# An attention and expert layer on one core: scattering the tokens pick by pick, and one shared chunk in front instead of two

## What was changed

`EARLY` falls from 2 to 1: one shared chunk in front, three in the close (18 blocks). `counts()` moves ahead of `down(1)`. POOL takes three blocks of `hidden` instead of four. The scatter is split by pick: pick 0 (16 DMAs) in the front; picks 1, 2 and 3 in the routed block, ahead of the splits of experts 2, 3 and 4; the waits every eight DMAs stay. The front now prepares experts 0 and 1. `load` reads from a new table how many picks the tile's expert can hold (min(expert, 3) + 1) and waits until so many are scattered. The shared result of the one early chunk stays in PSUM banks 5 to 7, its first tile in `raw`, until the routed loop is over, and is added then. In the close, tables by block (`SUMS`, `MOMENTS`, `MEANS`, `NORMS`, `POWERS`) set the order; sums of later tiles may stand ahead of their shared result.

```diff
-EARLY = NCH - 2
+EARLY = 1
+def scatter_pick(pool, k, xs, acc, slots, s_scat, s_ready):
+
+    for n in range(NT):
+        pool.indirect_dma_start(xs[:, :], bass.IndirectOffsetOnAxis(ap=slots[:, n, k:k + 1], axis=0),
+                                acc[:, n, :], None, bounds_check=MAXT * P - 1,
+                                oob_is_err=False).then_inc(s_scat[k], 16)
+        if n % DRAIN == DRAIN - 1:
+            pool.wait_ge(s_scat[k], 16 * (n + 1))
+    pool.nop().then_inc(s_ready, 1)
+
...
-    POOL_BLOCKS = 4
+    POOL_BLOCKS = 3
-    PIECES = 3 * QUARTERS
+    PIECES = 4 * QUARTERS
...
-            return (seq_slot(0), seq_slot(1), 0)[i // QUARTERS], quarter(i % QUARTERS)
+            return (seq_slot(0), seq_slot(1), 0, 1)[i // QUARTERS], quarter(i % QUARTERS)
...
-                for c in range(NCH):
-                    sp.wait_ge(s_scat[c], 16 * TPC * PICK)
+                sp.wait_ge(s_scat[0], 16 * NT)
                 sp.dma_start(x[:, :], xs[P:2 * P, :]).then_inc(x_in, 16)
...
+                        if c == 0 and q == 2:
+                            counts()
                         down(c, q - 1)
-                        if c == 0 and q == 3:
-                            counts()
...
-                            if done < PIECES:
+                            if done < 3 * QUARTERS:
                                 piece_high(done)
                                 done += 1
+                act.wait_ge(s_y, 1)
+                act.copy(raw[:, 0, :], b_y[0][:, :])
+                act.wait_ge(s_y, TPC)
+                while done < PIECES:
+                    piece_high(done)
+                    done += 1
...
-                for n in range(NT):
-                    for k in range(PICK):
-                        pool.indirect_dma_start(xs[:, :], bass.IndirectOffsetOnAxis(ap=slots[:, n, k:k + 1], axis=0),
-                                                acc[:, n, :], None, bounds_check=MAXT * P - 1,
-                                                oob_is_err=False).then_inc(s_scat[n // TPC], 16)
-                    if n % 2:
-                        pool.wait_ge(s_scat[n // TPC], 16 * PICK * (n % TPC + 1))
-                for c in range(NCH):
-                    pool.wait_ge(s_scat[c], 16 * TPC * PICK)
+                scatter_pick(pool, 0, xs, acc, slots, s_scat, s_ready)
...
                 dve.tensor_copy(slots[:, :, :], slot4[:, :, :]).then_inc(s_slots, 1)
-                for i in range(2 * QUARTERS, PIECES):
-                    piece_low(i)
...
+                    then(dve.tensor_scalar(texp[:, :], texp[:, :], float(PICK - 1), 1.0, ALU.min, ALU.add))
+                    then(dve.tensor_copy(needs[:, :], texp[:, :]))
+                for m in range(POOL_BLOCKS, NB):
                     hidden(dve, m)
-                    if more:
-                        x_low(c + 1, 0)
-                        x_low(c + 1, 1)
                     hidden_low(dve, m)
-                    if more:
-                        x_low(c + 1, 2)
-                        x_low(c + 1, 3)
-                    if c and q == 0:
-                        add_shared(c - 1)
-                    if c == 1 and q == 0:
+                    if m == POOL_BLOCKS:
+                        first_tiles()
+                        piece_low(2 * QUARTERS)
+                        piece_low(2 * QUARTERS + 1)
+                    if m == POOL_BLOCKS + 1:
+                        piece_low(2 * QUARTERS + 2)
+                        piece_low(2 * QUARTERS + 3)
                         shares()
-                    if c == 1 and q in (1, 2):
-                        weights((2 * q - 2, 2 * q - 1))
-                    if c == 1 and q == 3:
-                        first_tiles()
-                add_shared(EARLY - 1)
-
-
-def routed_and_close(nc, t, bank, acc, ident, xs, ys, tile_expert, first_tile, x, x_in, slots, pick_w, mv, rstd, neghalf,
-                     stats, whi, wlo, staged, s_piece, sb, sem):
+                weights(range(PICK))
+                for i in range(3 * QUARTERS, PIECES):
+                    piece_low(i)
...
+    SUMS = {1: (0,), 2: (1,), 3: (2, 3), 4: (4,), 5: (5,), 6: (6, 7), 7: (8,), 8: (9,), 9: (10,), 10: (11,), 12: (12,),
+            13: (13,), 14: (14,), 15: (15,)}
+    MOMENTS = {1: (0,), 2: (1,), 3: (2, 3), 6: (4, 5), 7: (6, 7), 12: (8,), 13: (9,), 14: (10,), 15: (11,)}
+    MEANS = {3: (0,), 4: (1,), 5: (2,), 6: (3,), 8: (4, 5), 9: (6,), 10: (7,), 13: (8,), 14: (9,), 15: (10,), 16: (11,)}
+    NORMS = {4: (0,), 5: (1,), 6: (2,), 7: (3,), 9: (4, 5), 10: (6,), 11: (7,), 14: (8,), 15: (9,), 16: (10,), 17: (11,)}
+    POWERS = {3: (0,), 4: (1,), 5: (2,), 6: (3,), 9: (4,), 10: (5,), 11: (6,), 12: (7,), 15: tuple(range(8, NT))}
...
-                pool.memset(spare[:, :], 0.0).then_inc(s_w, QUARTERS)
-                for f in range(1, SHARED + 1):
+                pool.memset(spare[:, :], 0.0).then_inc(s_w, 2 * QUARTERS)
+                for f in range(2, SHARED + 1):
+                    if f - 1 < PICK:
+                        scatter_pick(pool, f - 1, xs, acc, slots, s_scat, s_ready)
                     if f >= RING:
                         free_at = first_of(pool, f - RING + 1)
                         pool.wait_ge(s_dn, free_at)
                         pool.tensor_tensor(spare[:, 0:1], spare[:, 1:2], spare[:, 1:2], ALU.add)
...
                     gather(n)
-                    if n >= LAG:
-                        power(n - LAG)
-                for n in range(NT - LAG, NT):
-                    power(n)
+                    for i in POWERS.get(n, ()):
+                        power(i)
...
                     pe.wait_ge(c_hlo, m + 1)
                     if m == 0:
                         pe.wait_ge(s_y, end)
+                        pe.wait_ge(s_early, TPC)
...
                 def load(g):
 
                     r = act.snap(g * P)
+                    picks = act.value_load(needs[0:1, bass.ds(g, 1)], min_val=1, max_val=PICK)
+                    act.wait_ge(s_ready, picks)
                     act.dma_start(x[:, :], xs[bass.ds(r, P), :]).then_inc(x_in, 16)
...
+                    for n in NORMS.get(m, ()):
+                        normed(n)
+                for n in range(NT - TPC, NT):
+                    normed(n)
...
+                def summed_first(n):
+                    at = next(m for m, tiles in SUMS.items() if n in tiles)
+                    return n >= LATE and at < ((n - LATE) // TPC + 1) * NB
+
                 def late_add(i):
                     dve.wait_ge(c_y, i + 1)
+                    if summed_first(LATE + i):
+                        dve.wait_ge(s_sum, PICK * (LATE + i + 1))
...
                 def picks(n):
-                    if LATE <= n < NT - TPC:
+                    if n < LATE:
+                        dve.wait_ge(s_early, TPC)
+                    elif not summed_first(n):
                         dve.wait_ge(c_added, n - LATE + 1)
...
                 def moments(n):
-                    if n < NT - TPC:
-                        dve.wait_ge(s_sum, PICK * (n + 1))
-                    else:
-                        dve.wait_ge(c_added, n - LATE + 1)
+                    dve.wait_ge(s_sum, PICK * (n + 1))
+                    wait_for(dve, c_added, n - LATE + 1)
...
+                dve.wait_ge(s_ready, PICK)
+                for n in (1, 2, 3, 0):
+                    dve.tensor_tensor(acc[:, n, :], acc[:, n, :], raw[:, 0, :] if n == 0 else b_y[n][:, :],
+                                      ALU.add).then_inc(s_early, 1)
                 for k in range(KC):
                     late_x_low(0, k)
-                for n in range(NT):
-                    for m in block_after(n):
-                        late_block(m)
-                    picks(n)
-                    if n < NT - TPC:
+                for m in range(LCH * NB):
+                    late_block(m)
+                    for n in SUMS.get(m, ()):
+                        picks(n)
+                    for n in MOMENTS.get(m, ()):
                         moments(n)
-                        if n >= LAG:
-                            less_mean(n - LAG)
-                left = NT - TPC - LAG
+                    for n in MEANS.get(m, ()):
+                        less_mean(n)
                 for n in range(NT - TPC, NT):
-                    dve.wait_ge(s_sum, PICK * (n + 1))
                     late_add(n - LATE)
                     moments(n)
-                    less_mean(left)
-                    left += 1
-                for n in range(left, NT):
+                for n in range(NT - TPC, NT):
                     less_mean(n)
```

96 lines of the change are left out of this document (39 added, 57 removed).

## What the kernel has to compute

```python
scores = sigmoid(xf @ gate_w.T); biased = scores + expert_bias
# 16 experts in 4 groups; the 2 groups with the highest member stay
_, idx = top_k(masked, 4)
w = take(scores, idx); w = w / sum(w)
h = silu(einsum('td,edh->teh', xf, w1)) * einsum('td,edh->teh', xf, w3)
y = einsum('teh,ehd,te->td', h, w2, cw)
z = silu(xf @ sw1) * (xf @ sw3) @ sw2
x = layernorm(x + y + z)
```

## Where the time went without the edit

| | us |
|---|---|
| median of 3 runs | 2260.56 (2259.26 to 2261.16) |
| the profiled execution | 2261.06 |
| its span | 2259.2 |
| PE busy in the span | 2135.0 (95%) |
| DVE, ACT, POOL busy | 1444.7, 1187.5, 1372.4 |

### Its profile

The page is one execution under the profiler, slowest core; times in us unless marked ns, Lnnn a source line. Parts: engine busy times, 40 slices in busy tenths (PEclk is TensorE's granted clock), DMA queues, the critical chain, the costliest instruction groups (busy, mean ns, idle before and its releaser), DMA issues. The chain is left out here.

```text
span 2259.2 us, 43212 instructions
## 1 busy us (share of the span) xinstructions
PE 2135.0 (95%) x13185; PEld 1952.6 (86%) x13186; DVE 1444.7 (64%) x4586; ACT 1187.5 (53%) x3946; POOL 1372.4 (61%) x1952
## 2 busy tenths in 40 slices
PE   5899999999999999999999999896599999989997
PEld 3799999999999999999999998475499999979875
DVE  5688888888888888888888888543122222222277
ACT  2567767766767766766766767520133333323222
POOL 2787667767767767767767766046722203787484
PEclk8999999999999999999999999898699999999998
DMA  5600540000000000000000000334533323666365
GB/s 151 210 22 20 170 135 20 4 22 23 1 22 22 12 12 22 15 8 22 15 8 22 2 1 1 123 114 159 172 127 119 119 79 122 196 189 193 118 186 162
DMA packets 88026, 177.50 MB, mean 79 GB/s; under 512 B 11616, under 2 KB 40992, under 8 KB 87712
## 3 DMA queue, kind: packets, MB, share of 16 engines
q1 hardware_dynamic: 54224, 100.92, 14.4%
q10 hardware_dynamic: 23328, 40.73, 5.4%
q0 software_dynamic: 10288, 33.58, 4.6%
HBM read 108.06 MB, written 67.13 MB: 78 GB/s over the span
## 5 line engine op out<-in xcount | busy, mean ns | idle before, releaser
L957 PE MATMUL bank<-whi,xT_lo 128*128 128x384 f32 x1024 | 367.3, 359 | 4.2 <-PEq L180 3.2
L959 PE MATMUL bank<-whi,xT_hi 128*128 128x384 f32 x1024 | 345.6, 338 | 0.0
L958 PE MATMUL bank<-wlo,xT_hi 128*128 128x384 f32 x1024 | 345.5, 337 | 0.0
L810 POOL TENSOR_TENSOR cross<-nat,rope_tables 128x128 f32<-128x128 f32 x256 | 111.4, 435 | 363.9 <-DVE nat L659 363.9
L736 ACT COPY probT<-bank 128x128 f32<-128x128 f32 (+3 forms) x256 | 109.2, 426 | 303.6 <-PE bank L571 303.4
L1788 DVE TENSOR_TENSOR shlo<-bank,shhi 128x256 fp32r<-128x256 f32 x76 | 32.3, 425 | 287.7 <-ACT shhi L1713 287.7
L957 PE MATMUL bank<-ring_hi,xslo 128*128 128x352 f32 x600 | 203.2, 339 | 10.4 <-issue 9.0
L672 DVE SCALAR_TENSOR_TENSOR prob<-taken,prob 128x32 f32<-128x32 f32 (+15 forms) x256 | 207.0, 808 | 0.9 <-ACT prob L747 0.8
L957 PEld LDWEIGHTS bank<-whi,xT_lo 128*128 128x128 f32 x1024 | 193.8, 189 | 4.8 <-issue 3.5
L959 PE MATMUL bank<-ring_hi,xshi 128*128 128x352 f32 x600 | 195.3, 326 | 0.0
L958 PE MATMUL bank<-ring_lo,xshi 128*128 128x352 f32 x600 | 194.9, 325 | 0.0
(11 more groups left out here) (273 smaller groups left out, 6374.9 us busy)
## 6 DMA issues: line engine op xcount, KB each, us to landing
staged<-in_wexp SPq DMA_DIRECT2D x80, 544.0 KB, 4.0
slots_in<-zeros SPq DMA_DIRECT2D x41, 512.0 KB, 6.6
xslot<-slots_in ACTq DMA_DIRECT2D x76, 256.0 KB, 2.7
slots_out<-yslot ACTq DMA_DIRECT2D x76, 256.0 KB, 2.0
wraw<-in_wh SPq DMA_DIRECT2D x16, 768.0 KB, 4.3
slots_out<-zeros SPq DMA_DIRECT2D x9, 512.0 KB, 6.5
acc<-in_x SPq DMA_DIRECT2D x4, 1024.0 KB, 12.3
wo<-in_Wo SPq DMA_DIRECT2D x16, 256.0 KB, 2.6
```

Source lines behind the costliest of these rows:

```text
L810: pool.tensor_tensor(cross[:, :, :], nat[:, a.two, :, 0:2 * ROT], sin, ALU.mult).then_inc(s_mult, 1)
L957: pe.matmul(out, wl_, xh_, start=first, stop=False)
L958: pe.matmul(out, wh_, xl_, start=False, stop=False)
L959: return pe.matmul(out, wh_, xh_, start=False, stop=last)
```

## Measured

Faster: a run takes 1.2% less time than it did.

| | before | after |
|---|---|---|
| median | 2260.86 (4 runs, 2259.26 to 2261.55) | 2234.16 (4 runs, 2229.83 to 2235.65) |
| ratio | | 0.9879, 95% interval 0.9864 to 0.9894 |
| the profiled execution, its span | 2261.06, 2259.2 | 2235.65, 2233.8 |

It is 26.7 us faster, where 35.4 were forecast; 2234.2 lies 9.0 us above 2225.2 and inside the range. Four more runs of the same kernel, on the chip of the first experiments, had a median of 2231.15 (2226.66 to 2236.71); all eight together give 2232.6.

The account below looks back on a forecast made before the run. PE's work bounds the kernel, plus a 42.0 us wait in front for the 102 us scatter. -85.3 + 52.0 + 2.4 - 4.5 = -35.4, from 2261.06 to 2225.7, forecast as median 2225.2; range 2218 to 2240.

Parts of the forecast that it names:

- `counts()`: Front: following `up(2)`, `counts()` begins 10.8 us earlier, `slots` is done at 1487.3 and the first scatter goes out at 1488.2.
- Sixteen with two drains took 27.0 us and should be down at 1515.2: Front: pick 0's sixteen scatters, first out at 1488.2, take 27.0 us as in the earlier profile and end at 1515.2.
- The change of block took 5.75 us: Front's end: from SP's issue to the routed block's start takes 5.75 us, giving 1521.3 by the scatter.
- its two bounds: Routed block's start: 1521.3 by the scatter, about 1522.5 by DVE's tail; 1522.0 was taken, -85.3 us.
- DVE's tail: Front's end: DVE's last low parts, behind PE's end at 1510.6, finish at 1516.9.
- The routed loop at 0: Routed loop: waits on moved scatters, the register load on ACT and sharing DMA engines with tile loads cost 0.
- rival 3: Routed loop: scatters slow tile loads to 8.1 us, 3.0 us late each for 12 tiles; +36, 2261; chance 0.04.
- rival 4: Routed loop: ACT's register load binds on all 75 tiles; at 2.3 us, +53, 2278, slower than before; chance 0.03.
- The close, +52.0 and +2.4: Close: one more shared chunk on PE adds 52.0 us; PE's wait for DVE at block 6 adds 2.4 us.
- The tail, -4.5: Kernel's tail: sums done by block 15, so the last addition waits only for PE's last `down`; -4.5 us.
- Rival 2: Close: DVE becomes the bound, PE waits some 3 us at three more places; time 2235, chance 0.08.
- Rival 1: Front: moving `counts()` does not move `slots`, the scatter ends near 1526; time 2235, chance 0.05.

Follow-up runs that it names:

- the kernel before with `counts()` alone: Kernel before the change, with only `counts()` moved ahead of the second down product; median 2255.19 us, ratio to before 0.9972 to 0.9991.

## Review

### Why the prediction was right, and where its terms were off

**Right:** direction and mechanism, and the forecast's own range. Step by step, with times behind the start of `pickedb`:

- *`counts()`.* `slots` forecast at 14.2, measured 14.9; putting it back cost 9.4 us. The prediction noted that POOL, one block shorter, is free by then, and the kernel before with `counts()` alone shows that with the fourth block only 5.0 us reach the scatter.
- *"Sixteen with two drains took 27.0 us and should be down at 1515.2": the term that failed first.* It took 30.5 us. In the kernel before, the last four weight pieces went out at 1499.31, with the first scatter, and were through before POOL's first wait; now they go out 7.7 us behind the first scatter, two of them land in that wait and two behind it. The prediction took the 27.0 us from a row in which this traffic had another place. The first scatter was 0.8 late as well, and the 0.3 us put ahead of SP's load fell away: 4.0 us in all.
- *"The change of block took 5.75 us": the second.* It is no price of a jump. Most of it was POOL's DRAIN of 5.28 us behind 64 scatters; behind 16 the stretch from SP's load to the first turn is 2.64, and where DVE is last, 0.3 us from its end. 3.1 us too much. With the 0.7 us that the forecast added between its two bounds the errors cancelled to 0.1, by luck. DVE's tail, forecast to end at 43.8, ended at 43.7.
- *The routed loop at 0.* No wait on a scatter, as forecast, and rivals 3 and 4 are refuted for the loop: scatters beside it left the period of 6.71 us as it is without them (the loads at 1535.87 and 1543.14, beside the scatter of pick 1, landed in 2.75 and 2.90 us, where rival 3 had 8.1), and the register load, 0.6 us by the later start of the load (0.77 us behind the cast's start, where it was 0.15), stays hidden. +3.1 us were missed: 1.4 at the first two tiles, where the weight pieces start together, with 0.9 of them for the scatter (rival 3's mechanism, at this one place), and 1.6 in the period, half of which stays open.
- *The close, +52.0 and +2.4.* 51.9, and 2.3 for the wait. The clock was not in the sum; the stretch came out 1.0 above in one execution and 3.3 below in the other. The 106.8 us that the forecast built on had a slow start themselves (first silu 11.0 us behind the first turn); with `counts()` alone it is 8.6 and the close 104.2, and from there the forecast would have been 158.6.
- *The tail, -4.5.* Measured -4.5 to the last norm (16.2 to 11.7).
- *What has no step in the prediction: the end of the program.* The sum took the 3.1 us behind the last norm as fixed. The 48 scatters that were moved carried 48 x 0.0817 = 3.9 us of POOL's DRAIN from the front's end to the kernel's end, where nothing hides it. The prediction followed the DMAs past every queue, and not into the jump at the end of their block. Taken together the move is neutral: the two DRAINs are 5.28 + 5.90 = 11.18 us before and 1.36 + 9.82 = 11.18 after. The forecast was 3.1 us too dear at the first jump and 4.0 too cheap at the end, 0.9 on the pair.
- Rival 2 (DVE the bound in the close, three more waits): one wait, at the place named, 2.3 us. Rival 1: refuted by `slots`.

So of the 10.0 us between forecast and profile, 4.0 are the scatter, 3.1 the routed block and 0.9 the two jumps, less the 0.7 added between the bounds; the other 2.8 or so (ahead of the picks and in the close) are within the spread of executions, of which the clock makes a part.

### What to carry to other kernels

Read the DRAIN rows at the end of each block of code: GpSimd's grows with the number of indirect DMAs it has issued there, so a block that ends soon after GpSimd's last operation pays for all of them; let GpSimd end its program early, and give its last small operations to others. When a transfer's price is taken from a row, look what else was on the DMA engines in it, and what will be in the new order. A stand of PE costs its length and sometimes a stretch of lower clock behind it, so one execution's stretch is no measure to within 4 us: compare marks over several. And a stretch that a forecast builds on can hold such a slow start itself.

### What the runs showed of the hardware

- GpSimd's DRAIN at the end of a block of code: 1.36, 2.67, 5.28 us behind 16, 32, 64 indirect scatters; 5.90, 8.51, 9.82 us behind 64, 96 and 112 indirect DMAs in the last block. 0.0817 us each (of 128 rows), also when all of them have long landed: 9.82 us again where it began at 2200.2, 33 us behind the last landing.
- A scatter of 16 x 256 KB took 30.6 us (1490.78 to POOL's DRAIN at 1521.4) with a wait after eight, and 24.5 us (1488.45 to 1513.0) with the one wait at its end, 2.2 MB of weights beside it in both.
- The same program's close took 157.9 and 162.2 us in two executions, with a granted clock of 1.00 and of 0.86 in the 15 us behind the same stand of PE at its start, and of 1.00 and 0.97 behind that at block 6.
- A tile load of 256 KB issued within 3 us of four weight pieces of 544 KB took 7.3 us to land with no scatter in flight, and 8.2 us beside one; the median is 2.7 us.
- A product of 128 x 512 on GpSimd took 2.44 us beside DVE's low parts of weights, and 1.29 otherwise.
